# Gather stage: VectorE's residual behind the queries' low parts, rows turned in front of the last values tile, first values copied ahead of the weights

## The edit

VectorE's `residual` is split: the sum stays in `residual`, the statistics of the norm become `statistics`. For blocks 1 and 2 the queries' low parts of the block before go ahead of the residual, and the statistics go behind the next low parts of the context; ScalarE's square root moves with them. TensorE turns the rows of blocks 1 and 2 ahead of the last tile of `values(3)` and `values(5)`, and ScalarE takes their high parts ahead of the copy of that tile. ScalarE copies the first two tiles of `values(0)` ahead of its work on the query weights, and the first two of `values(1)` ahead of the first square root.

```diff
-            def values(u):
+            def values(u, tiles=range(QT)):
                 pe.wait_ge(t_ready, turn_at(f"c{u}") + KC)
-                for s in range(QT):
+                for s in tiles:
@@ TensorE
-            values(3)
+            values(3, range(QT - 1))
             turn(1)
+            values(3, range(QT - 1, QT))
             turn_context(4)
...
-            values(5)
+            values(5, range(QT - 1))
             turn(2)
+            values(5, range(QT - 1, QT))
@@ ScalarE (copy_values(u, tiles=range(QT)) likewise)
+            copy_values(0, range(2))
             act.wait_ge(loaded, 80)
...
             act.wait_ge(made, 3)
-            copy_values(0)
+            copy_values(0, range(2, QT))
             context_high(1)
+            copy_values(1, range(2))
             norm.scalar(act, 0, eps[:], 1.0 + EPS)
-            copy_values(1)
+            copy_values(1, range(2, QT))
             rows_high(0)
             context_high(2)
             queries_high(0)
-            norm.scalar(act, 1, eps[:], 1.0 + EPS)
             copy_values(2)
             context_high(3)
-            copy_values(3)
+            norm.scalar(act, 1, eps[:], 1.0 + EPS)
+            copy_values(3, range(QT - 1))
             rows_high(1)
+            copy_values(3, range(QT - 1, QT))
             context_high(4)
             queries_high(1)
-            norm.scalar(act, 2, eps[:], 1.0 + EPS)
             copy_values(4)
             context_high(5)
-            copy_values(5)
+            norm.scalar(act, 2, eps[:], 1.0 + EPS)
+            copy_values(5, range(QT - 1))
             rows_high(2)
+            copy_values(5, range(QT - 1, QT))
@@ VectorE
+
+            def statistics(b):
                 dve.wait_ge(x2_ready, b + 1)
                 norm.stats_of(dve, steps, [xin[:, b, s, :] for s in range(QT)])
...
             residual(0)
+            statistics(0)
             normalise(0)
             rows_low(0)
             context_low(2)
+            queries_low(0)
             residual(1)
-            queries_low(0)
             context_low(3)
+            statistics(1)
             normalise(1)
             move_null_scores(0)
             rows_low(1)
             context_low(4)
+            queries_low(1)
             residual(2)
-            queries_low(1)
             context_low(5)
+            statistics(2)
             normalise(2)
             move_null_scores(1)
             rows_low(2)
             context_low(6)
             residual(3)
+            statistics(3)
             queries_low(2)
```

More of the change, by code:

```diff
@@ L2302, in rows_high, with copy_values @@
                     act.activation(t_hi[:, c, :], tp[c][:], ACT.Copy).then_inc(t_hi_ready, 1)
-            def copy_values(u):
+            def copy_values(u, tiles=range(QT)):
                 if u >= 2:
                     act.wait_ge(v_stored[u % 2], 16 * (u // 2))
-                for s in range(QT):
+                for s in tiles:
                     n = QT * u + s
```

## The computation

```python
x = x + jnp.tanh(g_ffn[0]) * _L0_ffn_ref(...)     # mean of the two chosen experts' rows, gathered
xn = layer_norm(layernorm(x)) * gamma             # rows of 256
q = xn @ w_q                                      # 256 -> 512, with the score of the null key
k, v = jnp.split(ctx @ w_kv, 2, axis=-1)          # v: 1024 context rows of each of 4 blocks, 256 -> 512
```

## The kernel as it stood

| what | value |
|---|---|
| median of 3 runs | 2427.39 us (2427.1 to 2430.61) |
| profiled execution | 2425.47 us, span 2423.7 us, mean granted clock 0.965 |
| TensorE, whole span | 2227.2 us busy (92%) |
| gather stage on TensorE | 1637.86 us to about 1765.4 us |
| first writing of xn (L161, VectorE) | starts 1663.36 us, four in 1.38 us |
| first turning of rows (L2222, TensorE) | starts 1668.39 us |
| waits of TensorE in the stage for ScalarE's copies of values / the queries' low parts / the rows' low parts | 4.4 / 6.7 / 4.4 us |
| granted clock 1651.5 to 1655, 1733 to 1737.2, 1747 to 1750.7 us | 0.52, 0.59, 0.54 |

### Profiler output for the unedited kernel

The page is one execution under the profiler, slowest core; times in us unless marked ns, Lnnn a source line. Parts: engine busy times, 40 slices in busy tenths (PEclk is TensorE's granted clock), DMA queues, the critical chain, the costliest instruction groups (busy, mean ns, idle before and its releaser), DMA issues. The chain is left out here.

```text
span 2423.7 us, 47436 instructions
## 1 busy us (share of the span) xinstructions
PE 2227.2 (92%) x13920; PEld 1915.5 (79%) x13920; DVE 1806.2 (75%) x3313; ACT 1568.9 (65%) x2815; POOL 467.3 (19%) x519
## 2 busy tenths in 40 slices
PE   8799899899998878999999999988889998997898
PEld 7688688687786768999999999986767777785676
DVE  6799899899997676767767767744458787884565
ACT  3399799798895326666666666643358787883343
POOL 1330030210001002100000000105023243333343
PEclk9999999999999989999999999998999999998898
DMA  7621222212114846666656666727565454545100
GB/s 277 212 77 35 70 73 56 66 41 63 39 42 134 273 155 224 240 210 234 239 208 234 241 210 235 243 98 242 202 176 131 108 128 120 133 105 172 69 18 18
DMA packets 228356, 354.63 MB, mean 146 GB/s; under 512 B 79095, under 2 KB 137100, under 8 KB 228158
## 3 DMA queue, kind: packets, MB, share of 16 engines
q1 hardware_dynamic: 211246, 310.97, 40.1%
q0 software_dynamic: 9232, 28.83, 3.6%
q10 hardware_dynamic: 7680, 12.59, 2.1%
HBM read 271.34 MB, written 76.62 MB: 144 GB/s over the span
## 5 line engine op out<-in xcount | busy, mean ns | idle before, releaser
L1030 DVE TENSOR_TENSOR a_pt_lo<-a_t,a_pt_hi 128x512 fp32r<-128x512 f32 x768 | 501.5, 685 | 99.7 <-ACT a_pt_hi L924 86.3
L924 ACT ACTIVATE a_pt_hi<-a_t 128x512 fp32r<-128x512 f32 x768 | 432.5, 599 | 131.2 <-PE a_t L841 76.7
L841 PE MATMUL a_t<-a_ident,a_p 128*128 128x128 f32 x3072 | 429.6, 278 | 31.2 <-DVE a_pt_lo L1030 26.8
L917 ACT ACTIVATE a_p<-a_s,a_nmax 128x1024 f32<-128x1024 f32 x384 | 429.1, 1118 | 42.6 <-DVE a_nmax L1022 33.1
L841 PEld LDWEIGHTS a_t<-a_ident,a_p 128*128 128x128 f32 x3072 | 357.2, 141 | 119.3 <-DVE a_pt_lo L1030 44.8
L1993 DVE TENSOR_TENSOR e_w_lo<-e_raw,e_w_hi 128x1024 fp32r<-128x1024 f32 x276 | 325.0, 1228 | 36.8 <-ACT e_w_hi L1888 36.7
L854 PE MATMUL a_o<-a_pt_hi,a_vz 128*128 128x512 f32 x768 | 340.0, 443 | 10.2 <-issue 8.4
L1022 DVE CUSTOM_DVE_ANT_0 a_s<-a_s,a_bias 128x1024 f32<-128x1024 f32 x256 | 313.2, 1224 | 5.4 <-PE a_s L830 4.1
L855 PE MATMUL a_o<-a_pt_lo,a_vz 128*128 128x512 f32 x768 | 305.1, 397 | 0.0
L1888 ACT ACTIVATE e_w_hi<-e_raw 128x1024 fp32r<-128x1024 f32 x276 | 276.1, 1086 | 28.7 <-DMA e_raw<-in_L_ffn_W_dram 15.8
L1778 PE MATMUL e_l<-e_h_hi,e_w_hi 128*128 128x256 f32 x1024 | 286.4, 280 | 0.0
(11 more groups left out here) (414 smaller groups left out, 4342.0 us busy)
## 6 DMA issues: line engine op xcount, KB each, us to landing
e_raw<-in_L_ffn_W_dram SPq DMA_DIRECT2D x276, 512.0 KB, 5.7
a_ks<-k1s SPq DMA_DIRECT2D x64, 256.0 KB, 3.9
a_ks<-k0s SPq DMA_DIRECT2D x192, 64.0 KB, 2.1
k1s<-r_k_hi SPq DMA_DIRECT2D x8, 1024.0 KB, 4.3
k1s<-r_k_lo SPq DMA_DIRECT2D x8, 1024.0 KB, 7.2
v1s<-g_v_st SPq DMA_DIRECT2D x8, 1024.0 KB, 5.2
a_qs<-q1s SPq DMA_DIRECT2D x64, 128.0 KB, 2.6
a_kl<-k1s SPq DMA_DIRECT2D x32, 256.0 KB, 4.4
```

What stands on the lines that cost most here:

```text
L841: ins = pe.transpose(t_ps[t % 2][:, u * P:(u + 1) * P], p[j % NP][:, u, t * P:(t + 1) * P], ident[:])
L917: act.activation(p[j % NP][:, t, :], s_ps[t % 2][:], ACT.Exp, bias=nmax[:, jb, t:t + 1], scale=-1.0, accum_out=sums[:, jb, t:t + 1]).then_ ...
L924: act.activation(pt_hi[t % NB4][:], t_ps[t % 2][:], ACT.Copy).then_inc(hi_moved.sem, 1)
L1030: dve.tensor_tensor(pt_lo[t % NB4][:], t_ps[t % 2][:], pt_hi[t % NB4][:].bitcast(F32), ALU.subtract).then_inc(lo_moved.sem, 1)
```

## Timing with the edit

The edit saved 0.54% of the run time.

| | before | after |
|---|---|---|
| median of 6 runs each | 2428.73 us (2427.02 to 2430.61) | 2413.51 us (2411.5 to 2421.5) |
| ratio | | 0.9946, 95% interval 0.9928 to 0.9964 |
| span of the profiled execution | 2423.7 us | 2411.1 us |
| stage begins (first product of zeros, L185) | 1637.86 us | 1638.15 us |
| stage begins to first turning of rows | 30.53 us | 25.10 us |

The kernel became 13.1 us faster (2428.73 x 0.0054; the interval is 8.7 to 17.5 us). Gains in us are given in this way throughout, as the ratio of the runs applied to the median before; the plain difference of the two medians is 15.2 us here. The profiled executions differ by 12.6 us, and all of it lies in the gather stage: the stage is 13.0 us shorter, and begins 0.3 us later.

What follows compares the result with a forecast made beforehand. TensorE was taken to set the gather stage's end, so closed gaps shorten the kernel unless another input comes last. Gains of 4.7 + 4.4 + 2.3 = 11.4 us, plus half of some 1.7 us of clock loss, gave 2415.3 us, range 2411 to 2421.

Steps and rivals of the forecast that it cites:

- The rival: Gather stage: idle time in TensorE's waits brings half-clock stretches; without it four vanish, 1.7 us each, up to 6.8; chance unstated.
- The copies ahead, with xin then coming last: Start of gather stage: early copies close waits of 2.34 and 2.04 us; xin's landing limits the gain to 4.7 us.
- Both query waits of 2.22 and 2.21 us close: Fourth query tile, blocks 0 and 1: low parts ahead of residual and statistics close both gaps, 4.4 us; block 2 unchanged.
- A values tile of 1.4 us covers the wait of 1.13 us: Behind the turning of rows: a values tile covers the wait for the rows' low parts, twice, 2.3 us.
- The half clock behind the first query wait may go: Behind the first query gap: clock 0.62 for 4.5 us, some 1.7 us lost, may go too; half counted.
- Slower, because the clock is granted less without gaps: Without gaps, clock 0.62 over 40 us of work would cost 25 us, giving about 2441 us; slower had chance 0.04.
- The four terms: Gather stage: first turning 4.7 us, query gaps 4.4, rows' low parts 2.3, plus half of some 1.7 us of lost clock.

## Review

### Why the prediction was right

The forecast was 2415.3 us (2411 to 2421), and 2413.51 us was measured. The main cause of the gain is that three kinds of waits of TensorE, the engine that sets the end of the gather stage, were closed by giving it its inputs earlier: those for ScalarE's copies of values, for the queries' low parts and for the rows' low parts. TensorE's waits in the stage fell from 17.5 to 7.1 us, 10.4 us of the 13.0 us by which the stage became shorter. Another 1.4 us is half-clock time, that is, time in the stage in which TensorE's clock was granted at 1.2 instead of 2.4 GHz (18.3 us before, 15.5 after, counted at half its length), and 1.2 us remains.

That is one execution of each kernel. The timed runs agree on the waits: the span times the mean granted clock, an estimate of the span with no clock missing, averages 2339.7 us in 31 runs of the kernel before and 2329.8 us in the six of the kernel after, timed on another occasion, 9.9 us less (standard error 1.6); 17 more runs of the kernel before gave 2339.6 us.

The rival was that the granted clock did it, because TensorE idles less. With the waits of the kernel before filled with products of zeros, TensorE was idle for 3.8 us instead of 17.5 and the kernel took as long as before (ratio 1.0, 0.9982 to 1.0017). So less idle time by itself is worth nothing. The clock may still have added to the gain: the rest of the span, which the missing clock took, was 90.0 us on average before and 84.1 after, 5.9 us less, but with a standard error of 2.5 us, and with the load of xin cut in two it was only 1.5 us less than before.

- *The copies ahead, with xin then coming last, bring 4.7 us to the first turning of rows.* It came 25.1 us into the stage instead of 30.5, so 5.4 us. The mechanism held: VectorE stood idle 1.97 us on xin and TensorE then 0.84 us on xn, and with xin loaded in two pieces, the first block ahead, both waits vanished and the turning came at 24.3 us. With xin in two the turning came 6.3 us earlier than before, near the 6 us that the forecast gave to the copies if xin were no bound. The term was mis-sized: it took xin's 15.2 us in landing as given, and after the change it landed in 14.1 us. Why it landed sooner was not tried.
- *Both query waits of 2.22 and 2.21 us close, that of block 2 stays.* So it was. With VectorE's new order alone the median was 2423.1 us against 2431.0; by the ratio of the runs that is 6.1 us less (interval 2.4 to 10.0), where 4.4 was forecast.
- *A values tile of 1.4 us covers the wait of 1.13 us for the rows' low parts, twice.* Both waits are gone. With the earlier turnings alone the median was 2423.03 us, by the ratio also 6.1 us less (1.2 to 10.7); the forecast of 2.3 us is inside.
- *The half clock behind the first query wait may go, half counted, 0.85 us.* That stretch did go, and so did two others that stood behind waits. But the step looked only at what could go: a stretch of nearly 7 us came at 1704 us, where the clock had been full. The net of 1.4 us is one execution's, and that it came near the forecast's 0.85 us is luck, since other stretches made it up.
- *Slower, because the clock is granted less without gaps.* It was not. The mean clock over the span was 0.962 to 0.969 in the six timed runs after, 0.965 on average, and 0.963 on average in 31 runs before; the profiled execution after had the highest, 0.969.

The four terms taken from the median of 2427.39 us give 2415.1 us, not the 2415.3 stated, which changes nothing here. The sum left out one more thing: a wait costs more than its idle time. In the kernel before, the fourth query tile of block 0 started 3.79 us after the third (1674.28 to 1678.07 us) where tiles follow each other by 1.40 us, 2.39 us more for a wait shown as 2.22; and the next products behind it came 0.81 instead of 0.70 us later. That is some 0.28 us for a wait, read from one wait, and six fewer waits make about 1.7 us, an estimate near the 1.2 us that remains. What remains in the stage beside waits and half clock also falls as waits go, from 100.9 us with twelve waits to 98.9 and 99.7 us with six.

How the gain divides among the parts can't be read from the stage or the ratios alone. In the profiled executions the copies ahead, VectorE's order and the turnings, each alone, shortened the stage by only 1.0, 1.6 and 1.3 us, though their waits fell by 3.6, 5.6 and 3.1 us, as each spent 5 to 10 us more at half clock. Their timed gains of 2.4, 6.1 and 6.1 us add to 14.6 us beside 13.1, but each is uncertain by some 4 us, and without the copies the kernel gained 6.6 us (1.0 to 12.2). The span times the mean clock, averaged over the timed runs, is firmer: it fell by 3.1, 6.1 and 3.5 us for the three parts alone (standard errors 1.0 to 1.3), by 8.2 us without the copies (waits 6.9 us less) and by 11.0 us with xin in two (waits 11.5 us less). Whether the order after has less half-clock time on average is open: its stage with xin in two had 25.3 us of it, and two of the six timed runs of after took 2420.78 and 2421.5 us.

### What to carry to other kernels

Where one engine sets the end of a stage, list its waits in order of time, each with its releaser, and move what releases them ahead of work that nobody waits for; then look which transfer comes last once the engine arrives earlier, and take that as the bound of the term. A stage whose clock falls and recovers can't be judged by its length in one profile: the length less the engine's waits less half of the time at half clock was 98.9 to 100.9 us in seven orders of this stage, while the lengths themselves hid gains of 3 to 6 us in waits. Where timed runs carry their span and mean granted clock, the average of the product takes out most of what the clock adds (in 31 runs of the kernel before, the scatter fell from 4.3 to 2.5 us). Filling a wait with empty products is no substitute for closing it.

### What the runs showed of the hardware that was not expected

The clock falls in two places in this stage, and one of them has no idle time that the profile shows. In the eight profiled kernels, every half-clock stretch between the start of the stage and its last null scores began within 2 us of a wait of 1.9 us or more, or during or at most 5.5 us behind the beginning of a set of null scores, the small products that score the null key: 32 products of 16 columns, in 3.5 us at full clock. In the kernel after it looks like this on TensorE's timeline:

```profile
1703.57 0.26 PE L2245 MATMUL g_sn_ps<-g_nk_both,g_q_lo 128*128 128x16 f32 x1
1703.68 0.26 PE L2243 MATMUL g_sn_ps<-g_nk_both,g_q_hi 128*128 128x16 f32 x1
1703.79 0.31 PE L2245 MATMUL g_sn_ps<-g_nk_both,g_q_lo 128*128 128x16 f32 x1
1703.95 0.36 PE L2243 MATMUL g_sn_ps<-g_nk_both,g_q_hi 128*128 128x16 f32 x1
1704.16 0.36 PE L2245 MATMUL g_sn_ps<-g_nk_both,g_q_lo 128*128 128x16 f32 x1
...
1707.08 0.63 PE L105 MATMUL g_v<-g_wv_hi,g_c_lo 128*128 128x512 f32 x1
1707.51 0.63 PE L105 MATMUL g_v<-g_wv_hi,g_c_hi 128*128 128x512 f32 x1
```

The products start every 0.11 us, then every 0.21 us from 1703.95 on, with no bracket of idle time; the 512-column products behind them start every 0.43 us, where they started every 0.23 us at full clock. Neither place brings the fall each time: before, the null scores at 1687.5 and 1714.5 us and the waits ending at 1663.65 and 1706.55 us had none behind them. With products of zeros put into every wait, the falls behind waits were gone and all three early sets of null scores had one. The ends of products are modelled in the profile, and the null scores are small: 512 columns take 0.23 us at full clock, so 16 columns would take 0.007 us of the 0.11 us from one product to the next, an estimate. TensorE's rows without a gap are thus not TensorE at its peak. That the null scores' small products cause the fall was not tried by itself.

On the page "TensorE: Matmul & The Clock Gate" of the Trainium skill, the section "A second HAM failure mode: psum-queue depth-cycling" tells of a kernel in which short idle spells between groups of products make the clock swing between its two states. The trace agrees for three of the five waits of some 2 us in the kernel before: the clock fell to 0.50 around those ending at 1651.34, 1678.07 and 1733.48 us, and stayed full around the other two. The same page, under "What's actually happening", says that "the default state is throttled, and activity releases the throttle". The trace agrees in part: at 1703.95 us the clock fell while TensorE's rows showed it busy throughout, so a row without idle time is no sign here that the clock holds.
